# Another order of ScalarE's steps in the two projection stages of a two-layer kernel

## The chip, the cores and the metric

The kernel runs on one core of a Trainium2 chip. Its metric is the device time of one execution in microseconds (us); smaller is better. A core has TensorE (PE in the rows; PEld is its weight load), VectorE (DVE), ScalarE (ACT), GpSimd (POOL) and SyncE (SP), which issues DMA transfers. Each engine works through its own rows in order, and engines wait for one another by semaphores.

## What is computed

A sequence of 4096 tokens of width 256 goes through two layers. Each is a layer norm with attention of 16 heads (head size 16) and a residual, then a layer norm with a mixture of 8 experts and a residual. The change lies in the first stage of each layer, in which the normalised input is projected to queries, keys and values:

```python
x = x + attn_a(layernorm(x), Wq, Wk, Wv, Wu, bu)
x = x + ffn(layernorm(x), Wg, W1, W2, W3)
x = x + attn_b(layernorm(x), Wqkv, bqkv, Wout, bout, rel_emb)
x = x + ffn(layernorm(x), Wg, W1, W2, W3)

# first layer, attn_a:
q = rope(x @ Wq.T)
k = rope(x @ Wk.T)
v = x @ Wv.T

# second layer, attn_b:
qkv = x @ Wqkv + bqkv
q, k, v = jnp.split(qkv, 3, axis=-1)
```

The first layer turns queries and keys by the rotary tables and has no causal mask. The second has biases in place of the rotation, a causal mask and a relative bias.

## The kernel before

Each layer is a row of stages with a barrier between them: norm_project, find_shift, attend, close, route, run_experts. norm_project is called with rope true in the first layer (names begin with a_) and false in the second (b_). It goes over the 4096 tokens in 8 chunks of 512 (QW), with two buffers for nearly everything. The steps of chunk c:

- VectorE: measure(c) takes mean and variance (L391, L394); norm(c) writes the normalised tokens xn (L399, L405).
- ScalarE: root(c) takes the square root of the variance (L294).
- TensorE: flip(c, k), k = 0 and 1, transposes one half of the channels of the chunk into p_t (L238). There is one p_t, so each flip waits until the one before it was taken.
- ScalarE: take(c, k) copies p_t into xT (L300).
- TensorE: project(c) multiplies xT with the query and key weights into p_qk (L259); project_values(c, u), u = 0 and 1, does one half of the chunk's values into p_v (L269). project(c) waits for both takes of c and for leave(c - 1), which empties p_qk.
- ScalarE: leave(c) copies p_qk into qk, scaled, in the second layer with the bias (L317, four instructions); squares(c) writes the squares of qk (L327); take_values(c, u) copies values out of p_v (L335), in the first layer only, as in the second VectorE does it with the bias (add_bias, L433).
- VectorE, first layer only: turn(c) makes four products of qk with cos and sin (L446) and writes the turned queries and keys back in place (L451, L452). The write in place waits for squares(c).
- TensorE: norm(c) sums the squares by head (L248). VectorE: highest(c) takes their maximum (L421).
- ScalarE: high(c) rounds the turned qk into parts[0] (L309), after turn(c) in the first layer and after leave(c) in the second. VectorE: low(c) takes the remainder into parts[1] (L416).
- SP stores both parts and the values, and loads the cos and sin tables two chunks ahead.

The order on each engine is written out by hand. TensorE's loop is, from c = 0 on: flip(c+1, 0), project_values(c, 0), flip(c+1, 1), project(c+1), project_values(c, 1), norm(c). VectorE's in the first layer is turn(c), norm(c+2), measure(c+3), highest(c), low(c). ScalarE's loop in the kernel before:

```python
for c in range(steps):
    if c >= 1:
        high(c - 1)
        take_values(c - 1, 1)
        leave(c)
    if c + 1 < steps:
        take(c + 1, 0)
    squares(c)
    take_values(c, 0)
    if c + 1 < steps:
        take(c + 1, 1)
    if c + 2 < steps:
        root(c + 2)
high(steps - 1)
take_values(steps - 1, 1)
```

In the code below the stage's tiles and all of its engines' functions are to be seen.

Of the kernel before, what the change touches and what calls it, by code (L numbers as in the profile page):

```python
# [126 lines left out]
def norm_project(nc, name, K, source, w, qk_dram, v_dram, shift_dram, needs_shift, band, rope):  # L127
# [4 lines left out]
    steps = N // QW  # L132
    VT = QW // P
    with ExitStack() as ctx:
# [153 lines left out]
        @block.scalar  # L288
        def _(act):
            scale = HD ** -0.5  # L290

            def root(c):
                act.wait_ge(var_ready, VT * (c + 1))
                nc.scalar.activation(std[:, c % 2, :], moments[:, c % 2, :, 1], ACT.Sqrt, bias=eps[:, :]).then_inc(std_ready, 1)  # L294

            def take(c, k):
                act.wait_ge(flipped, 2 * c + k + 1)
                if c >= 2 and k == 0:
                    act.wait_ge(v_products, 2 * (c - 1))
                nc.scalar.copy(xT[:, c % 2, k, :], p_t[:, :]).then_inc(taken, 1)  # L300

            def high(c):

                b = c % 2
                if c >= 2:
                    act.wait_ge(stored[b], 16 * 8 * (c // 2))
                    act.wait_ge(lows, c - 1)
                act.wait_ge(rot, c + 1)
                nc.scalar.copy(parts[0][:, b], qk[:, b]).then_inc(highs, 1)  # L309

            def leave(c):

                act.wait_ge(products, c + 1)
                if c >= 2:
                    act.wait_ge(lows, c - 1)
                for m in range(4):
                    last = nc.scalar.activation(qk[:, c % 2, m, :], p_qk[:, m, :], ACT.Identity,  # L317
                                                bias=0.0 if rope else bias_s[:, m:m + 1],
                                                scale=scale if m % 2 == 0 else 1.0)
                last.then_inc(plain, 1)  # L320

            def squares(c):

                act.wait_ge(plain, c + 1)
                if c >= 1:
                    act.wait_ge(norms, c)
                nc.scalar.activation(square[:, :, :], qk[:, c % 2], ACT.Square).then_inc(squared, 1)  # L327

            def take_values(c, u):

                if rope:
                    if c >= 2:
                        act.wait_ge(v_stored[c % 2], 16 * (c // 2))
                    act.wait_ge(v_products, 2 * c + u + 1)
                    nc.scalar.copy(v[:, c % 2, 2 * u:2 * u + 2, :, HD:],  # L335
                                   p_v[:, 2 * u:2 * u + 2, :].rearrange("p t (h d) -> p t h d", d=HD)).then_inc(v_taken, 1)

            act.wait_ge(ready, 3)
            root(0)
            take(0, 0)  # L340
            take(0, 1)
            root(1)
            if not rope:
                act.wait_ge(band_ready, 1)
            leave(0)
            for c in range(steps):
                if c >= 1:
                    high(c - 1)
                    take_values(c - 1, 1)
                    leave(c)  # L350
                if c + 1 < steps:
                    take(c + 1, 0)
                squares(c)
                take_values(c, 0)
                if c + 1 < steps:
                    take(c + 1, 1)
                if c + 2 < steps:
                    root(c + 2)
            high(steps - 1)
            take_values(steps - 1, 1)  # L360

        @block.gpsimd
# [1246 lines left out]
```

## Time and profile before

| what | value |
|---|---|
| median of three runs | 4055.18 us |
| the three runs | 4055.18, 4055.34, 4040.78 us |
| profiled execution | 4048.96 us |
| its span, first to last instruction | 4047.1 us |
| mean granted clock of TensorE | 0.938 of full speed |
| busy over the span | PE 3529.8 us (87%), ACT 3055.4 us (75%), DVE 1010.6 us (25%), POOL 246.8 us (6%) |
| first layer's projections, up to attention | 0 to 171 us |
| first layer's attention | 171 to 2090 us |
| second layer's projections, up to attention | 2466 to 2608 us |

All rows come from one execution taken by the hardware profiler. The shares over the span are averages over stages with different limits, so a stage is read from its own stretch: the table of windows gives each engine's busy time and the granted TensorE clock in a stretch, and the timeline gives each engine's instructions in order, with the idle time before an instruction in square brackets and the instruction that ended it. A granted clock of 1.00 is 2.4 GHz and 0.50 is 1.2 GHz; a value between them over a stretch means that a part of it ran at either. Busy times of neighbouring instructions overlap a little, so starts are compared with starts.

### The profile page before, as it was taken

How to read it: one execution, taken by the hardware profiler on the slowest of the kernel's cores; microseconds unless marked ns; L12 is line 12 of the kernel's file. 1: busy time of each engine (PE TensorE's matmuls, PEld its weight loads, DVE VectorE, ACT ScalarE, POOL GpSimd, SP SyncE). 2: the span in 40 equal slices, each digit the busy share in tenths (PEclk: the TensorE clock that was granted, in tenths of full speed). 3: DMA queues.
4: the chain of work that ended last, by engine and by line, in shares of the span. 5: the costliest groups of instructions: out<-in, count | busy, mean ns of one | idle time of the engine just before them, and what ended most of it. 6: DMA issues, size and time to landing. Idle time of an engine off the chain costs nothing. (4 is left out here: it accounts for less than half of the span.)

```text
span 4047.1 us, 60992 instructions
## 1 busy us (share of the span) xinstructions
PE 3529.8 (87%) x22104; PEld 1283.0 (32%) x22104; DVE 1010.6 (25%) x2094; ACT 3055.4 (75%) x3002; POOL 246.8 (6%) x185
## 2 busy tenths in 40 slices
PE   7599999999999999999974696699899998996297
PEld 3222222222222222222223363323233232234154
DVE  6500000000000000000026434512324123136642
ACT  3499999999999999999951112499899998992011
POOL 0000000000000000000010341000000000001043
PEclk9799999999999999999987898899999999998599
DMA  6700003000110003000021345712212122014133
GB/s 207 195 12 12 14 14 60 14 14 11 37 41 14 8 15 66 8 14 14 10 77 59 94 105 160 218 26 49 50 33 55 28 45 56 14 28 137 38 101 72
DMA packets 154760, 225.14 MB, mean 56 GB/s; under 512 B 23312, under 2 KB 97680, under 8 KB 152208
## 3 DMA queue, kind: packets, MB, share of 16 engines
q1 hardware_dynamic: 142160, 204.19, 18.3%
q0 software_dynamic: 12288, 16.79, 2.4%
q8 instruction: 196, 3.21, 0.3%
q14 instruction: 116, 0.95, 0.1%
HBM read 127.30 MB, written 76.55 MB: 50 GB/s over the span
## 5 line engine op out<-in xcount | busy, mean ns | idle before, releaser
L866 ACT ACTIVATE a_probs<-a_scores 128x1024 f32<-128x1024 f32 (+1 forms) x1756 | 1861.5, 1473 | 35.9 <-PE a_scores L846 35.7
L826 PE MATMUL a_sums<-a_probs,a_values 128*32 128x512 f32 x8192 | 1104.7, 612 | 6.4 <-ACT a_probs L866 3.0
L866 ACT ACTIVATE b_probs<-b_scores 128x1024 f32<-128x1024 f32 (+1 forms) x908 | 967.6, 1305 | 48.0 <-PE b_scores L846 22.0
L846 PE MATMUL a_scores<-a_q_split,a_k_split 50*128 50x512 f32 x4096 | 869.2, 460 | 92.2 <-ACT a_probs L866 44.2
L846 PEld LDWEIGHTS a_scores<-a_q_split,a_k_split 50*128 50x128 f32 x4096 | 375.2, 186 | 1038.6 <-ACT a_probs L866 861.5
L826 PE MATMUL b_sums<-b_probs,b_values 128*32 128x512 f32 (+3 forms) x4608 | 578.0, 582 | 5.8 <-ACT b_probs L866 3.6
L846 PE MATMUL b_scores<-b_q_split,b_k_split 50*128 50x512 f32 (+3 forms) x2304 | 464.8, 443 | 91.5 <-ACT b_probs L866 40.3
L888 DVE COPY a_out_sb<-a_sums 128x512 f32<-128x512 f32 x32 | 22.1, 691 | 1764.7 <-PE a_sums L826 1764.7
L846 PEld LDWEIGHTS b_scores<-b_q_split,b_k_split 50*128 50x128 f32 x2304 | 214.9, 189 | 564.6 <-ACT b_probs L866 430.8
L902 DVE TENSOR_TENSOR b_scores<-b_scores,b_band 128x256 f32<-128x256 f32 (+2 forms) x560 | 181.3, 397 | 684.1 <-PE b_scores L846 683.4
L826 PEld LDWEIGHTS a_sums<-a_probs,a_values 128*32 128x32 f32 x8192 | 161.9, 108 | 355.6 <-issue 333.6
L826 PEld LDWEIGHTS b_sums<-b_probs,b_values 128*32 128x32 f32 x4608 | 96.6, 110 | 192.7 <-issue 167.1
L980 POOL TENSOR_TENSOR a_X<-a_X,a_bias 128x1024 f32<-128x1024 f32 x8 | 19.7, 2487 | 1917.9 <-issue 1917.9
L1448 ACT ACTIVATE a_gate<-a_p 128x512 f32<-128x512 f32 x32 | 19.1, 597 | 154.0 <-PE a_p L1401 154.0
L1448 ACT ACTIVATE b_gate<-b_p 128x512 f32<-128x512 f32 x32 | 19.1, 597 | 153.5 <-PE b_p L1401 153.5
L1401 PE MATMUL a_p<-a_xgT,a_w 128*128 128x512 f32 x256 | 116.7, 605 | 6.2 <-issue 5.4
L1401 PE MATMUL b_p<-b_xgT,b_w 128*128 128x512 f32 x256 | 116.2, 603 | 6.2 <-issue 5.4
L892 DVE RECIPROCAL a_inverse<-a_out_sb 128x512 f32<-128x512 f32 x32 | 107.3, 3353 | 1.4 <-DVE a_out_sb L879 0.3
L892 DVE RECIPROCAL b_inverse<-b_out_sb 128x512 f32<-128x512 f32 x32 | 107.2, 3350 | 0.8
L980 POOL TENSOR_TENSOR b_X<-b_X,b_bias 128x1024 f32<-128x1024 f32 x8 | 19.7, 2489 | 1063.5 <-issue 1063.5
L259 PE MATMUL a_p_qk<-a_xT,a_w_qk 128*128 128x512 f32 x128 | 68.4, 696 | 15.1 <-ACT a_xT L300 15.1
L1438 ACT COPY a_xgT<-a_p_t 128x512 f32<-128x512 f32 x16 | 9.3, 582 | 80.9 <-PE a_p_t L1392 80.9
(315 smaller groups left out, 1919.5 us busy)
## 6 DMA issues: line engine op xcount, KB each, us to landing
qk_parts<-a_part SPq DMA_DIRECT2D x64, 256.0 KB, 3.2
qk_parts<-b_part SPq DMA_DIRECT2D x64, 256.0 KB, 3.4
a_k_split<-qk_parts SPq DMA_DIRECT2D x96, 128.0 KB, 4.3
a_w<-in_w SPq DMA_DIRECT2D x24, 512.0 KB, 5.2
b_k_split<-qk_parts SPq DMA_DIRECT2D x96, 128.0 KB, 4.3
b_w<-in_w SPq DMA_DIRECT2D x24, 512.0 KB, 4.9
a_X<-in_x SPq DMA_DIRECT2D x16, 512.0 KB, 7.9
values<-a_v SPq DMA_DIRECT2D x8, 1024.0 KB, 4.0
```

What stands on the lines that cost most here:

```text
L259: last = nc.tensor.matmul(p_qk[:, m, :], w_qk[:, k, m, :], xT[:, c % 2, k, :], start=(k == 0), stop=(k == 1))
L826: last = nc.tensor.matmul(sums[h * 2 * HD:(h + 1) * 2 * HD, lo:lo + w], values[:, k, h * 2 * HD:(h + 1) * 2 * HD], probs[trip % PROBS][:, ...
L846: last = nc.tensor.matmul(scores[t % DEPTH][:, at:at + w], k_split[head_rows(h, ROWS), h // 2, k * P:(k + 1) * P], q_split[head_rows(h, RO ...
L866: nc.scalar.activation(probs[t % PROBS][:, 0:n * QW], scores[t % DEPTH][:, 0:n * QW], ACT.Exp).then_inc(exp_done, 1)
L888: nc.vector.tensor_copy(out_sb[:, s % 2, :], sums[:, :]).then_inc(out_read, 1)
L892: nc.vector.reciprocal(inverse[:, s % 2, :], out_sb[:, s % 2, :]).then_inc(inverted, 1)
L902: last = nc.vector.tensor_tensor(block_, block_, band[:, bass.ds(g * GROUP + h, heads_, 2), b:b + w], ALU.add)
L980: nc.gpsimd.tensor_tensor(X[:, tiles(c), :], X[:, tiles(c), :], bias[:, :, :].to_broadcast([P, VT, 256]), ALU.add).then_inc(based, 1)
L1401: last = nc.tensor.matmul(out[:, n % 2, 0:CAP], w[:, b, c, m * P:(m + 1) * P], xgT[:, b, c, :], start=(c == 0), stop=(c == C2 - 1))
L1438: nc.scalar.copy(xgT[:, e % 2, c, :], p_t[:, 0:CAP]).then_inc(taken, 1)
L1448: nc.scalar.activation(gate[:, n % 2, :], p_1[:, n % 2, 0:CAP], ACT.Silu).then_inc(gate_done, 1)
```

## The change

It touches ScalarE's loop in norm_project alone. In the first layer leave(c) comes ahead of take_values(c - 1, 1), still behind high(c - 1), and take(c + 1, 1) comes right behind take(c + 1, 0), ahead of squares(c) and take_values(c, 0). In the second layer, where take_values does nothing, take(c + 1, 1) moves in the same way, and high(c) is written at the end of the loop's turn c in place of the beginning of turn c + 1. The functions themselves and what they wait for are the same. The numbers of the lines below the change rise by three.

```diff
             for c in range(steps):
                 if c >= 1:
-                    high(c - 1)
+                    if rope:
+                        high(c - 1)
+                    leave(c)
                     take_values(c - 1, 1)
-                    leave(c)
                 if c + 1 < steps:
                     take(c + 1, 0)
+                    take(c + 1, 1)
                 squares(c)
                 take_values(c, 0)
-                if c + 1 < steps:
-                    take(c + 1, 1)
                 if c + 2 < steps:
                     root(c + 2)
-            high(steps - 1)
+                if not rope:
+                    high(c)
+            if rope:
+                high(steps - 1)
             take_values(steps - 1, 1)
```

ScalarE in the first layer, one turn of the loop, from the rounding of one chunk (L309) through the copies of values (L335), leave (L317), the takes (L300) and the squares (L327) to the root (L294), as a difference:

```order
 L309 CAST a_part<-a_qk 128x2048
+L317 ACTIVATE a_qk<-a_p_qk 128x512 x4
 L335 COPY a_v<-a_p_v 128x32x16
-L317 ACTIVATE a_qk<-a_p_qk 128x512 x4
-L300 COPY a_xT<-a_p_t 128x512
+L300 COPY a_xT<-a_p_t 128x512 x2
 L327 ACTIVATE a_square<-a_qk 128x2048
 L335 COPY a_v<-a_p_v 128x32x16
-L300 COPY a_xT<-a_p_t 128x512
 L294 ACTIVATE a_std<-a_moments,a_eps 128x4
```

Leave has moved ahead of a copy of values, and the second take ahead of the squares and the other copy of values; the rounding stands first as before.

ScalarE in the second layer, one turn of the loop in the kernel before, from leave to the next leave:

```order
L317 ACTIVATE b_qk<-b_p_qk,b_bias_s 128x512 x4
L300 COPY b_xT<-b_p_t 128x512
L327 ACTIVATE b_square<-b_qk 128x2048
L300 COPY b_xT<-b_p_t 128x512
L294 ACTIVATE b_std<-b_moments,b_eps 128x4
L309 CAST b_part<-b_qk 128x2048
L317 ACTIVATE b_qk<-b_p_qk,b_bias_s 128x512 x4
```

Seven rows, with the rounding (L309) right ahead of the next leave. The same turn of the changed kernel:

```order
L317 ACTIVATE b_qk<-b_p_qk,b_bias_s 128x512 x4
L300 COPY b_xT<-b_p_t 128x512 x2
L327 ACTIVATE b_square<-b_qk 128x2048
L294 ACTIVATE b_std<-b_moments,b_eps 128x4
L309 CAST b_part<-b_qk 128x2048
L317 ACTIVATE b_qk<-b_p_qk,b_bias_s 128x512 x4
```

Only the second take has moved, ahead of the squares; the rounding is where it was, between the root and the next leave.

## Rows read from the trace of the kernel before

**Rows 1.** Windows, attention of the first layer; busy us and instructions by engine.

```profile
core 0: us, PE busy (x) PEld busy (x) DVE busy (x) ACT busy (x) POOL busy (x), PEclk, DMA share, GB/s
171.00:2090.00 1919.00, 1833.11 (x12288) 537.05 (x12288) 143.06 (x72) 1866.68 (x1760) 6.92 (x1) 0.98 0.11 23
```

**Rows 2.** Windows of single chunks, two of the first layer, one of the second.

```profile
65.90:80.70 14.80, 12.34 (x44) 6.83 (x44) 13.57 (x23) 7.88 (x12) 0.00 (x0) 1.00 0.73 240
80.70:97.20 16.50, 14.04 (x44) 7.43 (x44) 13.52 (x23) 7.88 (x12) 0.00 (x0) 0.90 0.69 231
...
2534.60:2547.60 13.00, 12.18 (x45) 6.95 (x45) 8.27 (x21) 7.33 (x10) 0.00 (x0) 1.00 0.70 245
```

**Rows 3.** Timeline of TensorE, first layer's projections; columns in the first line.

```profile
start us, us, engine line op out<-in xcount [idle before <-releaser]
...
30.33 0.63 PE L238 MATMUL a_p_t<-all_ident,a_xn 128*128 128x128 f32 x4 [0.56 <-ACT a_xT L300]
33.01 8.83 PE L259 MATMUL a_p_qk<-a_xT,a_w_qk 128*128 128x512 f32 x16 [2.05 <-ACT a_xT L300]
...
65.91 7.13 PE L259 MATMUL a_p_qk<-a_xT,a_w_qk 128*128 128x512 f32 x16 [2.05 <-ACT a_xT L300]
72.88 1.89 PE L269 MATMUL a_p_v<-a_w_v,a_xT 128*128 128x256 f32 x8
...
78.04 0.63 PE L238 MATMUL a_p_t<-all_ident,a_xn 128*128 128x128 f32 x4 [0.42 <-ACT a_xT L300]
80.72 8.83 PE L259 MATMUL a_p_qk<-a_xT,a_w_qk 128*128 128x512 f32 x16 [2.05 <-ACT a_xT L300]
```

**Rows 4.** Timeline of ScalarE, first layer's projections.

```profile
36.80 1.90 ACT L309 CAST a_part<-a_qk 128x2048 fp32r<-128x2048 f32 x1 [3.66 <-DVE a_qk L452]
...
74.86 0.58 ACT L335 COPY a_v<-a_p_v 128x512 f32<-128x512 f32 x1 [1.74 <-PE a_p_v L269]
75.34 2.07 ACT L317 ACTIVATE a_qk<-a_p_qk 128x512 f32<-128x512 f32 x4
77.26 0.63 ACT L300 COPY a_xT<-a_p_t 128x512 f32<-128x512 f32 x1
...
80.00 0.66 ACT L300 COPY a_xT<-a_p_t 128x512 f32<-128x512 f32 x1
...
85.97 1.90 ACT L309 CAST a_part<-a_qk 128x2048 fp32r<-128x2048 f32 x1 [5.12 <-DVE a_qk L452]
```

**Rows 5.** Timeline of VectorE, first layer's projections.

```profile
75.35 1.38 DVE L421 TENSOR_REDUCE a_top<-a_p_norm 16x1 f32<-16x512 f32 x2 [1.15 <-PE a_p_norm L248]
...
78.85 2.34 DVE L446 TENSOR_TENSOR a_prod<-a_qk,a_cos 128x1024 f32<-128x1024 f32 x2
...
83.50 1.23 DVE L451 TENSOR_TENSOR a_qk<-a_prod 128x1024 f32<-128x1024 f32 x1
...
87.28 1.40 DVE L391 BATCH_NORM_STATS2 a_stats<-a_X 128x6 f32<-128x256 f32 x4
88.60 0.36 DVE L394 BATCH_NORM_AGGREGATE a_moments<-a_stats 128x2 f32<-128x6 f32 x4
...
143.18 2.34 DVE L446 TENSOR_TENSOR a_prod<-a_qk,a_cos 128x1024 f32<-128x1024 f32 x2
```

**Rows 6.** Timeline of TensorE, second layer's projections.

```profile
2491.91 0.63 PE L238 MATMUL b_p_t<-all_ident,b_xn 128*128 128x128 f32 x4 [0.98 <-ACT b_xT L300]
2494.10 8.83 PE L259 MATMUL b_p_qk<-b_xT,b_w_qk 128*128 128x512 f32 x16 [1.57 <-ACT b_xT L300]
...
2515.71 1.89 PE L269 MATMUL b_p_v<-b_w_v,b_xT 128*128 128x256 f32 x8
...
2518.07 0.66 PE L238 MATMUL b_p_t<-all_ident,b_xn 128*128 128x128 f32 x4
...
2520.29 0.60 PE L238 MATMUL b_p_t<-all_ident,b_xn 128*128 128x128 f32 x4
2521.68 7.13 PE L259 MATMUL b_p_qk<-b_xT,b_w_qk 128*128 128x512 f32 x16 [0.80 <-ACT b_xT L300]
```

**Rows 7.** Timeline of ScalarE, second layer's projections: both takes of one chunk.

```profile
2518.76 0.59 ACT L300 COPY b_xT<-b_p_t 128x512 f32<-128x512 f32 x1 [0.43 <-PE b_p_t L238]
...
2521.06 0.57 ACT L300 COPY b_xT<-b_p_t 128x512 f32<-128x512 f32 x1
```

## The prediction

> **What bounds the kernel now.** First the busy time by stretch: attention, from 171 us on, keeps TensorE and ScalarE busy nearly throughout [rows 1], and the change leaves it alone. Then the timelines of both projection stages, engine by engine, as the chain of waits reaches back only to 3820 us and shows neither. In the first layer a chunk takes 14.8 us at a granted clock of 1.00 (2.4 GHz) or 16.5 us at 0.90, which is a part of it at 1.2 GHz; in the second layer 13.0 us [rows 2]. No engine fills these: VectorE, the fullest, is busy 13.6 of them. It is a loop through two engines. Count from E, the end of a projection, which is the start of the values behind it: for the middle chunks 72.88 [rows 3]. ScalarE copies values at E+1.98, empties the projection at E+2.46, takes the first transpose at E+4.38, squares, copies values, and takes the second transpose only at E+7.12 [rows 4]; the next projection starts at E+7.84, and TensorE had stood idle 0.42 and 2.05 us [rows 3]. So each chunk pays for ScalarE's order, and the stage's end follows from the last chunk's rotation on VectorE at 143.18 [rows 5].
>
> **The change, first layer.** No instruction is added or removed, on any engine; TensorE's, VectorE's and SP's rows stay as they are. Three things move on ScalarE.
>
> (1) *Projected chunk ahead of the values, second transpose ahead of the squares.* leave can start when the projection's last matmul ends, 65.91 + 7.13 = 73.04 or E+0.16 [rows 3]. Call L the start of leave. The values copy then starts at L+1.92, the first transpose at L+2.40 (74.86 to 75.34, 75.34 to 77.26) [rows 4], or when its flip is done: E+2.36 plus 0.69, from the second layer, where ScalarE waits for nothing else [rows 6, 7]. The second flip starts 0.78 behind that take (77.26 to 78.04) [rows 3, 4], or once TensorE has the values behind it, E+4.58 [rows 6]. Its take follows after 0.69, and the projection 0.72 later (80.00 to 80.72). So the next projection P = the later of E+5.99 and L+4.59, against E+7.84 now: up to 1.85 a chunk.
>
> (2) *What is late next.* A projection lasts 6.97 (65.91 to 72.88) at full clock; where part of it is at half clock it lasts 1.70 more (8.83 against 7.13) [rows 3]. TensorE's own loop is thus 5.99 + 6.97 = 12.96, or 14.66. VectorE's chain, T being the start of a rotation: to the end of the last aggregate 88.60 + 0.36 - 78.85 = 10.11, then maximum and remainder, 78.85 - 75.35 = 3.50: 13.61 [rows 5]. The maximum starts 2.47 after E (72.88 to 75.35), so T is also at least E+5.97. The third loop is the rounding, high, which stays ahead of leave: it starts at T+7.12 (78.85 to 85.97) and lasts 1.90 [rows 4, 5], so L is at least T+9.02, where now the wait for the values covers it. Over two chunks 9.02 + 4.59 + 6.97 + 5.97 = 26.55, or 13.28 a chunk. At full clock VectorE's 13.61 is the longest of the three; at half clock TensorE's 14.66.
>
> (3) *Covers.* Leave is now queued behind high with nothing between, and the values, both takes and TensorE's next projection behind leave: that is in the loop above. Squares move back. The second take starts at L + 2.40 + 0.78 + 0.69 = L+3.87, and a take, the squares and a values copy last 2.74 together (77.26 to 80.00) [rows 4], so the squares are done by L+6.6. The rotation's in-place write needs them at T+4.65 (78.85 to 83.50) [rows 5]. With VectorE as the bound T is L + 13.61 - 9.02 = L+4.59, so the write comes at L+9.2: 2.6 left. The next normalised chunk is written ahead of the statistics, which start at T+8.43 (78.85 to 87.28) [rows 5]; TensorE flips it at E+2.36, where E is T + 6.97, so at T+9.3: 0.9 left. SP's stores and table loads keep their triggers; the stores that high needs are two chunks old. At zero, all of them; what each costs if gone is under the rivals.
>
> *Sum.* The first chunk: flip at 30.33, take 0.69 later, projection at 31.74 against 33.01 [rows 3]. With full clock E1 = 38.71; the first rounding ends by 38.70 (36.80 + 1.90) [rows 4], so T1 = 44.68. Four chunks at 13.61 give T5 = 99.12. The last two have no statistics, so the rounding binds: L6 = 108.14, P7 = 112.73, E7 = 119.70, T7 = 125.67. Against 143.18: 17.5 us. What follows T7 is as before, the last store included.
>
> *The clock.* The trace shows no projection behind gaps of the new length. Behind 0.42 and 2.05 (with a flip between) some projections run partly at half clock, some not [rows 2, 3]; behind 0.98 and 1.57 one does; behind 0.80 alone none [rows 6]. After the change the gaps are 0.65 (the second flip at L+3.18, which is E+5.23, in place of E+4.58) and some 0.8 behind it, nearest to the 0.80: I take full clock. The other end is half clock in every projection: E1 = 40.41, six times 14.66, T7 = 134.34, a gain of 8.8; with the first alone at half, 15.8. The page "TensorE: Matmul & The Clock Gate" of the Trainium skill, section "A second HAM failure mode: psum-queue depth-cycling", says that a loop in which TensorE idles a little between groups often enough makes the clock swing between its levels, so that the throughput falls. By it something between 8.8 and 12.2 would stand in the sum, and not the 17.5. The rows of the second layer, with 0.80 of idle in every chunk and 1.00 granted, speak against it [rows 2, 6].
>
> **The change, second layer.** The rounding of a chunk, moved to the end of its own turn, stands in the same place as before, behind the root and ahead of the next leave: nothing. The second take leaves its place behind the squares. In the first chunk the flip of 2491.91 gives a projection at 2491.91 + 0.69 + 0.72 = 2493.32 against 2494.10: 0.8. In the six others the take starts at 2520.98 in place of 2521.06 [rows 6, 7]: 0.5 together. In all 1.3, or 3.0 if the second projection, partly at half clock now (8.83), comes out at full. Squares and rounding end no later than needed: VectorE asks for the rounding only behind the values of the chunk's second half, after the next projection.
>
> Together 17.5 + 1.3 = 18.8. The profiled execution took 4048.96 (span 4047.1 and 1.86 around it), so it would take 4030. The median of the three runs is 6.2 above it, at 4055.18; for that the forecast is **4036**.
>
> **The rivals.**
> *Clock not recovered*: the projections alternate as now, four of six at half clock: E7 = 40.41 + 6 x 5.99 + 4 x 8.67 + 2 x 6.97 = 124.97, T7 = 130.94, a gain of 12.2, with the second layer 13.5: 4042. All at half: 10.1, 4045. For it: the gaps shrink but stay. Against: the 0.80 rows. It is how the rule of the Trainium skill's page above would come out here.
>
> *The change does not act*: ScalarE's new order is held up as long as the old one, because the rotation's write now waits for the squares behind both takes. Then only the first chunks gain, 1.3 + 1.3: 4053. It would need a second take 2.6 later than worked out.
>
> *Slower*: attention starts some 18 us earlier and its 12288 matmuls fall differently against the clock. It is granted 0.98 over 1919 us [rows 1]; the three runs of one kernel already differ by 14.6. From a loss of 18.8, 1% of that stage, the kernel is no faster; with one of 25 it takes 4061. Against: ScalarE is busy 1867 of these 1919 us and hides a slower TensorE in part.
>
> **How the numbers follow.** Forecast 0.62 (4036, or 4035 with the second layer's projection at full clock), clock not recovered 0.25, no action 0.08, slower 0.05. The range goes from 4020, the lowest run of 4040.78 less 20.5, to 4046, just over the all-half case; no action and slower lie outside, 0.13, and some of the spread of runs. About 0.5% is what a measurement of this kernel can tell from no change: 20.3 us. The forecast of 18.8 to 20.5 lies beside that bound, and the runs spread by more than the difference: of its 0.62 I count 0.36 as faster and 0.26 as within; of the clock rival 0.04 and 0.21; no action within; of slower 0.03 beyond the bound.
>
> **What would show it.** Right: rotations of the middle chunks 13.6 apart with VectorE idle nearly nowhere, ScalarE's leave starting right behind high about 2 us after a projection's end, the last rotation near 126, attention starting 17 to 18 us earlier, granted clock 1.00 in these chunks, the second layer 13.0 a chunk as before. Wrong: chunks 14.7 apart and projections of 8.83 (the clock), the in-place write waiting for squares, a flip waiting for the normalised chunk, or an attention stage of another length.

## The result, and the profile after

The changed kernel takes 4031.83 us (median of 14 runs, 4022.5 to 4037.91) against 4051.58 us before (14 runs, 4040.78 to 4061.36). The ratio is 0.9952, with a 95% interval of 0.9941 to 0.9964: 0.48% less, some 19 us, with 14.6 to 23.9 us as the interval (the medians themselves differ by 19.75). The forecast was 18.8 us less, 4036.

The two profiled executions differ by more, 4047.1 against 4020.7 us of span, as the one of the changed kernel is the fastest of its 14 runs (4022.5). Where they differ is read from SP, which loads the first queries when attention starts. The timeline of SP in the kernel before, then in the changed one (start, duration, engine, line, operation):

```profile
171.37 2.15 SPq L519 DMA_DIRECT2D a_q_split<-qk_parts  x4
...
2466.27 0.38 SPq L190 DMA_DIRECT2D b_X<-middle  x1
...
2607.60 2.14 SPq L519 DMA_DIRECT2D b_q_split<-qk_parts  x4
```

```profile
152.31 2.17 SPq L522 DMA_DIRECT2D a_q_split<-qk_parts  x4
...
2446.63 0.38 SPq L190 DMA_DIRECT2D b_X<-middle  x1
...
2583.88 2.63 SPq L522 DMA_DIRECT2D b_q_split<-qk_parts  x4
```

The first layer's stage ends 19.1 us earlier; the second layer's lasts 137.25 in place of 141.33, 4.1 less (0.7 of it behind the stage's last matmul, where the change moves nothing). The remaining 3.3 of the 26.4 lie in stages that the change leaves alone, and are put down to the spread of the runs.

The chunks of the changed kernel, in the table of windows (busy us and instructions of PE, PEld, DVE, ACT, POOL, then granted clock, DMA share, GB/s), to be laid beside [rows 2]:

```profile
70.30:83.95 13.65, 12.34 (x44) 6.83 (x44) 13.53 (x23) 7.91 (x12) 0.00 (x0) 1.00 0.82 270
83.95:97.60 13.65, 12.34 (x45) 6.83 (x45) 13.53 (x23) 7.90 (x12) 0.00 (x0) 1.00 0.81 271
2499.20:2512.00 12.80, 12.13 (x44) 6.89 (x44) 12.53 (x23) 7.36 (x10) 6.30 (x16) 1.00 0.72 244
```

VectorE does the same 13.5 us of work in a chunk, but the chunk is now hardly longer than that: 13.65 in place of 14.8 or 16.5. The granted clock is 1.00. The timeline of ScalarE (to be laid beside [rows 4]; idle time before an instruction in brackets):

```profile
77.69 1.90 ACT L309 CAST a_part<-a_qk 128x2048 fp32r<-128x2048 f32 x1 [4.94 <-DVE a_qk L455]
79.49 2.05 ACT L317 ACTIVATE a_qk<-a_p_qk 128x512 f32<-128x512 f32 x4
81.41 0.61 ACT L335 COPY a_v<-a_p_v 128x512 f32<-128x512 f32 x1
81.88 0.63 ACT L300 COPY a_xT<-a_p_t 128x512 f32<-128x512 f32 x1
83.32 0.59 ACT L300 COPY a_xT<-a_p_t 128x512 f32<-128x512 f32 x1 [0.81 <-PE a_p_t L238]
83.80 1.91 ACT L327 ACTIVATE a_square<-a_qk 128x2048 bf16<-128x2048 f32 x1
```

Leave follows the rounding with no wait of its own; the projection had ended before, as TensorE's timeline shows (beside [rows 3]):

```profile
30.36 7.13 PE L259 MATMUL a_p_qk<-a_xT,a_w_qk 128*128 128x512 f32 x16 [0.68 <-ACT a_xT L300]
...
77.29 1.89 PE L269 MATMUL a_p_v<-a_w_v,a_xT 128*128 128x256 f32 x8
...
79.65 0.66 PE L238 MATMUL a_p_t<-all_ident,a_xn 128*128 128x128 f32 x4
...
82.65 0.63 PE L238 MATMUL a_p_t<-all_ident,a_xn 128*128 128x128 f32 x4 [0.62 <-ACT a_xT L300]
83.95 7.13 PE L259 MATMUL a_p_qk<-a_xT,a_w_qk 128*128 128x512 f32 x16 [0.67 <-ACT a_xT L300]
```

E is 77.29, leave starts at E+2.20 and the next projection at E+6.66, where it was E+7.84. The idle pair is 0.62 and 0.67 in place of 0.42 and 2.05, and every projection behind such a pair lasts 7.13. VectorE's timeline (beside [rows 5]) has no idle time before the maximum of a middle chunk any more:

```profile
70.57 2.34 DVE L449 TENSOR_TENSOR a_prod<-a_qk,a_cos 128x1024 f32<-128x1024 f32 x2
...
77.70 1.38 DVE L408 TENSOR_SCALAR a_xn<-a_X,a_moments,a_rstd 128x256 f32<-128x256 f32 x4
...
80.71 1.37 DVE L424 TENSOR_REDUCE a_top<-a_p_norm 16x1 f32<-16x512 f32 x2
...
84.21 2.34 DVE L449 TENSOR_TENSOR a_prod<-a_qk,a_cos 128x1024 f32<-128x1024 f32 x2
...
88.86 1.23 DVE L454 TENSOR_TENSOR a_qk<-a_prod 128x1024 f32<-128x1024 f32 x1
...
124.18 2.34 DVE L449 TENSOR_TENSOR a_prod<-a_qk,a_cos 128x1024 f32<-128x1024 f32 x2
```

Rotations are 13.64 apart, and the last begins at 124.18 against 143.18. In the second layer (TensorE, beside [rows 6]) the second projection runs at full clock:

```profile
2472.24 0.63 PE L238 MATMUL b_p_t<-all_ident,b_xn 128*128 128x128 f32 x4 [0.98 <-ACT b_xT L300]
2473.54 7.13 PE L259 MATMUL b_p_qk<-b_xT,b_w_qk 128*128 128x512 f32 x16 [0.68 <-ACT b_xT L300]
...
2497.91 0.60 PE L238 MATMUL b_p_t<-all_ident,b_xn 128*128 128x128 f32 x4
2499.18 7.13 PE L259 MATMUL b_p_qk<-b_xT,b_w_qk 128*128 128x512 f32 x16 [0.67 <-ACT b_xT L300]
```

### The profile page after: what moved, and what is told of

It is laid out like the page before. It is cut to its first block and busy times, and to the rows that moved or that the text cites. A ratio compares the mean times of both kernels' runs of the same rounds, so it can differ in the third digit from the quotient of the medians.

```text
span 4020.7 us, 60992 instructions
## 1 busy us (share of the span) xinstructions
PE 3514.8 (87%) x22104; PEld 1278.8 (32%) x22104; DVE 1011.4 (25%) x2094; ACT 3056.1 (76%) x3002; POOL 248.9 (6%) x185
## 5 line engine op out<-in xcount | busy, mean ns | idle before, releaser
L1451 ACT ACTIVATE a_gate<-a_p 128x512 f32<-128x512 f32 x32 | 19.1, 597 | 154.0 <-PE a_p L1404 154.0
L1451 ACT ACTIVATE b_gate<-b_p 128x512 f32<-128x512 f32 x32 | 19.1, 597 | 153.4 <-PE b_p L1404 153.4
L1441 ACT COPY b_xgT<-b_p_t 128x512 f32<-128x512 f32 x16 | 9.3, 582 | 80.7 <-PE b_p_t L1395 80.7
```

Of the source, the lines that this page charges most:

```text
L1441: nc.scalar.copy(xgT[:, e % 2, c, :], p_t[:, 0:CAP]).then_inc(taken, 1)
L1451: nc.scalar.activation(gate[:, n % 2, :], p_1[:, n % 2, 0:CAP], ACT.Silu).then_inc(gate_done, 1)
```

## The experiments

All are timed against the kernel before on the same chip. How much less time a kernel takes ("17 us less") is worked out from the ratio. As the totals of one kernel spread by 12 to 27 us from run to run, each is read from its trace first: the start of the last rotation, and the distance to it from the start of the second projection. The latter is free of the first projection, which lasted 8.6 to 10.1 us, with no relation to the edits (8.63 in the changed kernel's profile, 10.00 in that of its repetition below, 9.99 before).

**The second take alone** (first layer only, on the kernel before):

```diff
                 if c + 1 < steps:
                     take(c + 1, 0)
+                    if rope:
+                        take(c + 1, 1)
                 squares(c)
                 take_values(c, 0)
-                if c + 1 < steps:
+                if c + 1 < steps and not rope:
                     take(c + 1, 1)
```

> The kernel before with one part of the change: in the first layer the second take stands right behind the first; leave stays behind the copy of values, and the second layer is as before. Theory (VectorE's chain of 13.6 us a chunk is the bound, and moving the take is what frees TensorE): values at E+1.98, leave at E+2.46, projection at about E+6.57 in place of E+7.84; behind a rounding that ends late the distance from its end to the next projection is the same as in the changed kernel, so rotations lie 13.6 us apart and the last one starts at 124 to 127 us; about 17 us less than before. Rival (moving leave ahead of the values does half of the work): rotations about 14.8 apart, some 9 us less than before.

Median 4035.71, ratio 0.9958 (0.9940 to 0.9977), 17 us less. VectorE's rotations:

```profile
71.50 2.34 DVE L448 TENSOR_TENSOR a_prod<-a_qk,a_cos 128x1024 f32<-128x1024 f32 x2
...
85.13 2.34 DVE L448 TENSOR_TENSOR a_prod<-a_qk,a_cos 128x1024 f32<-128x1024 f32 x2
...
125.10 2.34 DVE L448 TENSOR_TENSOR a_prod<-a_qk,a_cos 128x1024 f32<-128x1024 f32 x2
```

They are 13.63 apart, and the last is 93.83 behind the second projection (31.27); the changed kernel has 93.82 (30.36 to 124.18), the kernel before 110.17 (33.01 to 143.18). In the first layer the take alone gives the whole gain; leave ahead of the values adds nothing to it.

**Leave ahead of the values alone** (first layer only, on the kernel before):

```diff
                 if c >= 1:
                     high(c - 1)
+                    if rope:
+                        leave(c)
                     take_values(c - 1, 1)
-                    leave(c)
+                    if not rope:
+                        leave(c)
```

> The kernel before with the other part: in the first layer leave stands ahead of the copy of values; the second take stays behind squares and values, and the second layer is as before. Theory: the take is still late, the projection starts at about E+6.5 or 5.86 behind leave, which gives 13.9 us a chunk at full clock and 15.2 where each projection runs partly at half clock; TensorE stands idle about 1.7 us in one piece ahead of it, between the 0.8 that kept full clock and the 2.05 that did not, so 4 to 12 us less than before. Rival (leave does most of the work): over 12 us less, rotations 13.6 apart.

Median 4036.73, ratio 0.9970 (0.9956 to 0.9985), 12 us less. Its TensorE:

```profile
31.60 10.16 PE L259 MATMUL a_p_qk<-a_xT,a_w_qk 128*128 128x512 f32 x16 [2.05 <-ACT a_xT L300]
...
48.06 7.13 PE L259 MATMUL a_p_qk<-a_xT,a_w_qk 128*128 128x512 f32 x16 [1.28 <-ACT a_xT L300]
...
62.27 7.13 PE L259 MATMUL a_p_qk<-a_xT,a_w_qk 128*128 128x512 f32 x16 [2.05 <-ACT a_xT L300]
...
89.98 7.13 PE L259 MATMUL a_p_qk<-a_xT,a_w_qk 128*128 128x512 f32 x16 [1.84 <-ACT a_xT L300]
```

The last rotation starts at 130.64, and the six spaces from the second rotation (47.58) to it are 13.84 on average: the 13.9 expected at full clock, not the rival's 13.6. It is 99.04 behind the second projection, 11.1 less than in the kernel before, at the upper end of the 4 to 12 expected. The surprise is the clock. From the third projection on all ran at full clock, behind 1.28 to 2.05 us of idle time in one piece. Leave alone thus takes away only a part of the wait, and half of its gain, 5.5 us, is the clock: five projections of 8.83 before against one of 10.16. The two parts, 16.3 and 11.1, do not add up to the 16.4 of both, as with the take alone VectorE is already the bound.

**The second layer's part alone** (on the kernel before):

```diff
                 if c + 1 < steps:
                     take(c + 1, 0)
+                    if not rope:
+                        take(c + 1, 1)
                 squares(c)
                 take_values(c, 0)
-                if c + 1 < steps:
+                if c + 1 < steps and rope:
                     take(c + 1, 1)
```

> The kernel before with the second layer's part alone: its second take ahead of the squares; the rounding there is issued in the same place in either kernel. Theory: 0.8 us in the first chunk and 0.1 in each of the six others, 1.3 together, and 1.7 more where the second projection comes out at full clock: 1.3 to 3.4 us less, which the times alone can hardly tell from none; first layer as before, last rotation near 143 us. Rival (the rounding in its own turn frees VectorE or the stores): over 5 us less.

Median 4047.35, ratio 0.9997 (0.9987 to 1.0007): no difference in the times. In the trace the second layer is the changed kernel's, TensorE's first flip, second projection and last sum of squares:

```profile
2473.32 1.11 PE L238 MATMUL b_p_t<-all_ident,b_xn 128*128 128x128 f32 x4 [26.54 <-DVE b_xn L407]
...
2491.29 7.13 PE L259 MATMUL b_p_qk<-b_xT,b_w_qk 128*128 128x512 f32 x16 [0.67 <-ACT b_xT L300]
...
2581.61 0.60 PE L248 MATMUL b_p_norm<-b_square,b_heads 128*16 128x512 bf16 x4 [0.34 <-DVE b_top L423]
```

From the first to the last 108.29 us (108.31 in the changed kernel); the kernel before has 2475.19 to 2586.85, 111.66. That is 3.4 less, of which 1.7 is the second projection's clock. The rival's 5 us did not come.

**What is the bound now? The remainder on GpSimd** (on the changed kernel; low of chunks 0 to 6 leaves VectorE):

```diff
+            if rope:
+                for c in range(steps - 1):
+                    low(c, pool, nc.gpsimd)
             pool.wait_ge(lane_flags, 1)
...
-                low(c)
+                if not rope or c == steps - 1:
+                    low(c, dve, nc.vector)
```

> The changed kernel, and in the first layer the remainder (low) of chunks 0 to 6 runs on GpSimd in place of VectorE; that of the last chunk stays on VectorE. Theory (VectorE's chain of 13.6 us sets the pace of the changed kernel): that chain falls to 11.4, TensorE's own loop of 12.96 becomes the bound, rotations lie 13.0 apart, 3 to 4 us less than the changed kernel, 22 to 24 less than before. Rival A (the rounding on ScalarE, which stands ahead of leave, or the clock sets the pace): rotations stay 13.6 apart, no gain over the changed kernel. Rival B (GpSimd and VectorE get in each other's way): VectorE's instructions get longer, and the chunk is over 13.6.

Median 4028.74, ratio 0.9945 (0.9929 to 0.9961), not to be told from the changed kernel's 0.9952. GpSimd, then VectorE:

```profile
79.39 4.53 POOL L374 TENSOR_TENSOR a_part<-a_qk,a_part 128x2048 fp32r<-128x2048 f32 x1 [8.97 <-ACT a_part L309]
```

```profile
78.73 1.39 DVE L408 BATCH_NORM_STATS2 a_stats<-a_X 128x6 f32<-128x256 f32 x4
...
80.43 1.38 DVE L429 TENSOR_REDUCE a_top<-a_p_norm 16x1 f32<-16x512 f32 x2
81.74 4.40 DVE L454 TENSOR_TENSOR a_prod<-a_qk,a_cos 128x1024 f32<-128x1024 f32 x2
86.06 2.35 DVE L454 TENSOR_TENSOR a_prod<-a_qk,a_sin 128x1024 f32<-128x1024 f32 x2
```

The pair of products with cos lasts 4.40 in place of 2.34: the first of the two takes 3.27 us, the second 1.21. It is through 2.2 us after GpSimd's subtraction ends at 83.92, as if its first had waited for that. The statistics beside it last 1.39 as ever. Rotations are 13.5 apart in the middle chunks. VectorE's instructions get longer, as in rival B, and what its chain lost by the remainder comes back as waiting, though the chunk is not over the 13.6 that the rival named. From the second projection (31.79) to the start of attention (152.29) the stage is 1.3 us shorter than in the repetition of the changed kernel below (31.80 to 153.62), not the 3 to 4 expected. The page "GPSIMD Engine Reference" of the Trainium skill, section "8. Key points", says that GpSimd shares with VectorE its interfaces to SBUF, the on-chip memory, and contends with VectorE instructions that read two inputs from there. The trace agrees: the products read two such inputs and were held up, the statistics read one and were not.

**The same with half of it** (on the changed kernel; GpSimd takes two of the four blocks, VectorE the others; a second semaphore, upper, is waited for beside lows):

```diff
+                    nc.gpsimd.tensor_tensor(parts[1][:, b, 2:4], qk[:, b, 2:4], parts[0][:, b, 2:4].bitcast(F32), ALU.subtract).then_inc(upper, 1)
...
-                nc.vector.tensor_tensor(parts[1][:, b], qk[:, b], parts[0][:, b].bitcast(F32), ALU.subtract).then_inc(lows, 1)
+                n = 2 if rope and c < steps - 1 else 4
+                nc.vector.tensor_tensor(parts[1][:, b, 0:n], qk[:, b, 0:n], parts[0][:, b, 0:n].bitcast(F32), ALU.subtract).then_inc(lows, 1)
```

> The changed kernel, and in the first layer GpSimd takes the remainder of two of the four blocks of chunks 0 to 6, VectorE the other two. Theory (VectorE's 13.64 a chunk is the bound; in pool_low VectorE's first product waited until GpSimd's 4.5 us subtraction was over, 2.34 us becoming 4.40): GpSimd's half lasts some 2.3 us and ends while VectorE takes statistics and maximum, which were not held up; VectorE's chain falls by 1.1 to 12.5, and TensorE's own loop becomes the bound with the 12.82 of the second layer's chunks; the last rotation starts about 89.0 behind the second projection's start in place of 93.8, 4 to 5 us less than the changed kernel, about 24 less than before. Rival A (another loop, over ScalarE's rounding, sets the 13.64): chunks stay near 13.6, under 1.5 us less. Rival B (any work on GpSimd holds VectorE up by as much as it saves): chunks 13.5 or more, as in pool_low.

Median 4024.39, ratio 0.9941 (0.9920 to 0.9961). GpSimd, VectorE and TensorE:

```profile
77.83 2.37 POOL L390 TENSOR_TENSOR a_part<-a_qk,a_part 128x1024 fp32r<-128x1024 f32 x1 [10.45 <-ACT a_part L314]
```

```profile
77.17 1.40 DVE L408 BATCH_NORM_STATS2 a_stats<-a_X 128x6 f32<-128x256 f32 x4
...
79.12 1.38 DVE L439 TENSOR_REDUCE a_top<-a_p_norm 16x1 f32<-16x512 f32 x2 [0.28 <-PE a_p_norm L251]
80.43 1.20 DVE L434 TENSOR_TENSOR a_part<-a_qk,a_part 128x1024 fp32r<-128x1024 f32 x1
81.56 2.34 DVE L464 TENSOR_TENSOR a_prod<-a_qk,a_cos 128x1024 f32<-128x1024 f32 x2
...
120.03 2.34 DVE L464 TENSOR_TENSOR a_prod<-a_qk,a_cos 128x1024 f32<-128x1024 f32 x2
```

```profile
31.21 7.13 PE L262 MATMUL a_p_qk<-a_xT,a_w_qk 128*128 128x512 f32 x16 [0.68 <-ACT a_xT L303]
...
82.50 7.13 PE L262 MATMUL a_p_qk<-a_xT,a_w_qk 128*128 128x512 f32 x16 [0.67 <-ACT a_xT L303]
...
95.33 7.13 PE L262 MATMUL a_p_qk<-a_xT,a_w_qk 128*128 128x512 f32 x16 [0.67 <-ACT a_xT L303]
```

VectorE now waits for TensorE before its maximum, the products are at 2.34 again, and chunks are 12.83 apart, TensorE's own loop. From the second projection to the last rotation it takes 88.82, 5.0 less than in the changed kernel. VectorE was its bound. The loop through ScalarE's rounding has the remainder in it too, but once in two chunks: 1.07 us less there (2.27 to 1.20) would have shortened a chunk by 0.5, and it fell by 0.8. In its trace attention starts at 147.99 us, against 153.62 in the repetition below, of which 0.6 lies ahead of the second projection (31.21 and 31.80). In totals the intervals of the two overlap.

**How much of it is the clock?** (on the kernel before, its order kept; two matmuls that nothing reads fill TensorE's wait):

```diff
                     flip(c + 1, 1)
+                    if rope:
+                        for i in range(2):
+                            nc.tensor.matmul(p_norm[64:64 + HEADS, :], K["ident"][:, 0:HEADS], w_qk[:, i, :, :].rearrange("p m n -> p (m n)"),
+                                             start=True, stop=True)
                     project(c + 1)
```

> The kernel before with its order, and in the first layer two matmuls whose result nothing uses, 1.7 us together, on TensorE between the second flip and the projection, where it waits 2.05 us for ScalarE's second take. It parts the two halves of the change's gain. Theory: the projections partly at half clock come from the idle pair of 0.42 and 2.05 us; with the gap filled all run at full clock, 6.97 us, chunks are 14.8 us apart in place of 14.8 or 16.5, five projections save 1.7 each: 7 to 9 us less than before, last rotation near 135; the rest of the change's 17.7 is the wait itself. Rival A (the clock has nothing to do with this gap): some projections still last 8.8, no gain. Rival B (the fillers come late and push the projection): chunks longer than before.

Median 4043.01, ratio 0.9976 (0.9960 to 0.9992), 10 us less. TensorE:

```profile
74.41 0.63 PE L238 MATMUL a_p_t<-all_ident,a_xn 128*128 128x128 f32 x4 [0.42 <-ACT a_xT L304]
74.97 1.89 PE L286 MATMUL a_p_norm<-a_w_qk,all_ident 128*16 128x512 f32 x4
77.09 7.13 PE L259 MATMUL a_p_qk<-a_xT,a_w_qk 128*128 128x512 f32 x16 [0.23 <-ACT a_xT L304]
```

All projections from the second on last 7.13, chunks are 14.8 apart, and the last rotation starts at 134.45, 101.68 behind the second projection (32.77): 8.5 less than the 110.17 before, by work that nothing uses. That is five projections of 1.70. So of the change's first-layer gain about half is the clock, if the clock is counted first, and the rest the shorter wait itself.

**The changed kernel once more**, on the same chip as the last two:

> The changed kernel once more, on the same chip as half_pool and keep_warm, to compare their traces and times with: rotations 13.6 apart, about 93.8 us from the second projection's start to the last rotation, 17 to 22 us less than before.

Median 4033.94, ratio 0.9957 (0.9941 to 0.9973), 17 us less; from the second projection (31.80) to the last rotation (125.63) 93.83. Its first projection took 10.00, and attention starts at 153.62. So of the 19.1 by which the two profiled executions differ there, 1.3 is the first projection and 17.8 the change.

## Why the prediction was right, and where it was off

*The bound before*, a loop through TensorE and ScalarE at E+7.84: shown by take_only and leave_only, where ScalarE's order alone shortens it, and by keep_warm, where the order is kept and chunks stay 14.8 apart at full clock.

*The sum of the first layer* was 17.5: second projection at 31.74, last rotation at 125.67, 93.93 between. Measured: 93.82, in the repetition 93.83 and, with the take alone, 93.83. The new bound was VectorE's chain at 13.61; it is 13.64, and half_pool shows that it is the bound. Two small errors nearly cancel: the four chunks at VectorE's pace took 54.55 in place of 54.44 (43.30 to 97.85), the last two, bound by the rounding, 26.33 in place of 26.55 (97.85 to 124.18). Against the kernel before, with a first projection of the same length, the last rotation of the repetition is 17.55 us earlier.

*Part (1), two moves in one step.* The prediction gave leave and the take one common price. It did not part them, though its own loops could: behind a rounding that ends late the distance from its end to the next projection is the same whichever of leave and values goes first. take_only shows that the take alone gives the whole.

*The clock.* Taken at full from the nearest row, 0.80 of idle: it came so, behind 0.62 and 0.67. The reason given was the length of the idle time, and that is not shown: leave_only ran at full clock behind as much as 2.05. The level came out right, but the reason for it is open, and some of it is luck. The rival that left it at half in a part of the projections, 0.25, did not come about, as the granted 1.00 of these chunks shows. What was at half clock in the kernel before, behind 0.42 and 2.05, keep_warm prices: 8.5. The Trainium skill's page "TensorE: Matmul & The Clock Gate", section "A second HAM failure mode: psum-queue depth-cycling", tells of a loop whose frequent small idle times make the clock swing between its levels. The trace of the kernel before agrees, with five of seven projections partly at half clock; that of the changed kernel shows no such swing in its middle chunks.

*The second layer*: forecast 1.3, or 3.0 with its second projection at full clock; measured 3.4 from the first flip to the last sum of squares. This term was mis-sized: the likelier value was taken with the projection at half clock, and it came out at full. The regular chunks gained 0.12 (12.94 to 12.82) in place of 0.08, as the take follows its flip by 0.64 (2497.91 to 2498.55) and not by 0.69. By the traces the two layers thus gained some 21 us (17.55 and 3.4), more than the forecast's 18.8. The total's interval of 14.6 to 23.9 holds both, so that it came within 1 us of 18.8 is in part luck.

*The covers.* The in-place write did not wait for the squares, nor a flip for the normalised chunk: VectorE's and TensorE's rows above have no such idle time. The squares end at 85.71 and the write starts at 88.86, 3.1 later (2.6 forecast); the normalised chunk ends at 79.08 and its flip starts at 79.65, 0.6 later (0.9 forecast). That the rounding of the second layer is issued in the same place as before was read from the order; second_only has the changed kernel's second layer to 0.02 us without that edit.

*Attention* and what follows it in the first layer lasted 2294.3 us (152.31 to 2446.63) against 2294.9 before (171.37 to 2466.27), and attention was granted 0.98 as in [rows 1]: the slower rival did not come about. That stretch lasted 2283.8 to 2299.7 in the other profiles, so its agreement to 0.6 us is chance; what speaks against the rival is that the totals fell by about what the two stages gained.

## What to carry to other kernels

Write each loop between engines as a sum of starts, from one instruction to the same one a chunk later, and compare the loops: the longest after the edit gives the gain, and two edits that shorten the same loop do not add up. When the wait that an edit removes lies ahead of matmuls, price the clock with it: about half of the first layer's gain was TensorE at full clock again. Where another engine is to relieve the new bound, place its work beside instructions that it does not hold up (here the statistics, with one input from SBUF), and size it to end before the next one that it does (here the products, with two).

## What was not expected

A single wait of 1.28 to 2.05 us ahead of a projection left it at full clock in leave_only, six times of six from the third projection on, while 2.05 behind another of 0.36 to 0.56, with one flip between, gave half clock in five of seven before, and in the one such projection of leave_only. What decided between these was not tried. And GpSimd's subtraction of 4.53 us held two of VectorE's products up by 2.1 us in the middle chunks, but one of 2.37 us cost VectorE nothing. Both start 0.66 us behind the start of VectorE's statistics (78.73 and 77.17). The short one ends at 80.20, ahead of VectorE's remainder at 80.43, the next of its instructions with two inputs; the long one ends at 83.92, well behind the start of the product at 81.74.
